# End of a step rearranged on all engines: reciprocals widened on ScalarE, weighted values normalised ahead of the next group's first scores

**Profiler page.** How to read it: one execution, slowest core, us unless ns; L and a number is a source line. 1 busy time by engine, 2 the same in 40 slices (tenths; PEclk the granted TensorE clock), 3 DMA queues, 4 the chain that set the end, 5 groups by cost and what they waited for, 6 DMA issues and landing times. The chain is left out here.

```text
span 673.8 us, 14946 instructions
## 1 busy us (share of the span) xinstructions
PE 597.2 (89%) x4962; PEld 516.6 (77%) x4962; DVE 511.9 (76%) x966; ACT 475.0 (70%) x1534; POOL 471.3 (70%) x347
## 2 busy tenths in 40 slices
PE   3746698989899898989899998989899998999984
PEld 2634587978788797879788797979787887978783
DVE  2466579797988879797878978797979879785422
ACT  2327495959688695959597795959597886959431
POOL 6626577886868597786868695877868695964243
PEclk9756699999999899999999998999999999999998
DMA  5909171543627181634527190634437171810000
GB/s 172 229 6 203 32 188 34 162 91 112 125 92 158 31 188 46 171 79 130 104 94 156 33 216 26 170 70 143 92 111 139 61 173 32 190 31 2 17 18 16
DMA packets 51392, 69.79 MB, mean 104 GB/s; under 512 B 4523, under 2 KB 38852, under 8 KB 47140
## 3 DMA queue, kind: packets, MB, share of 16 engines
q1 hardware_dynamic: 51364, 69.44, 42.7%
HBM read 48.25 MB, written 20.97 MB: 103 GB/s over the span
## 5 line engine op out<-in xcount | busy, mean ns | idle before, releaser
L513 ACT ACTIVATE prob<-prob,minus_max 128x128 f32<-128x128 f32 x512 | 198.0, 396 | 13.4 <-DVE minus_max L746 13.4
L408 POOL TENSOR_TENSOR prob<-prob,neg 128x1024 f32<-128x1024 f32 x64 | 157.7, 2464 | 5.0
L404 POOL TENSOR_TENSOR prob<-adj_t,we 128x1024 f32<-128x1024 f32 x64 | 124.1, 1940 | 30.4 <-PE ps_t L995 25.7
L513 ACT ACTIVATION_READ_ACCUMULATOR prob<-prob,minus_max 128x1 f32 x512 | 100.2, 196 | 0.0
L711 DVE TENSOR_TENSOR prob<-ps_s,prob 128x1024 f32<-128x1024 f32 x48 | 57.8, 1204 | 36.0 <-PE ps_s L936 36.0
L955 PE MATMUL ps<-h_hi,w_hi 128*128 128x256 f32 (+1 forms) x272 | 81.9, 301 | 2.3 <-POOL h_lo L418 2.3
L524 ACT ACTIVATE probT<-ps_t 128x512 f32<-128x512 f32 x128 | 69.0, 595 | 19.4 <-PE ps_t L995 19.4
L746 DVE TENSOR_REDUCE minus_max<-prob 128x8 f32<-128x1024 f32 x64 | 77.8, 1215 | 1.2
L955 PE MATMUL ps<-h_hi,w_lo 128*128 128x256 f32 (+1 forms) x272 | 78.0, 287 | 0.0
L955 PE MATMUL ps<-h_lo,w_hi 128*128 128x256 f32 (+1 forms) x272 | 77.9, 286 | 0.0
L995 PE MATMUL ps_t<-ident,prob 128*128 128x128 f32 x512 | 70.8, 283 | 1.1 <-ACT probT L524 1.1
(11 more groups left out here) (195 smaller groups left out, 1696.5 us busy)
## 6 DMA issues: line engine op xcount, KB each, us to landing
Q<-qk_dram SPq DMA_DIRECT2D x64, 256.0 KB, 4.6
qk_dram<-q_split SPq DMA_DIRECT2D x16, 512.0 KB, 2.8
qk_dram<-k_split SPq DMA_DIRECT2D x16, 512.0 KB, 3.4
K<-qk_dram SPq DMA_DIRECT2D x32, 256.0 KB, 6.9
K<-qk_dram SPq DMA_DIRECT2D x64, 128.0 KB, 7.7
xt<-in_x_dram SPq DMA_DIRECT2D x16, 256.0 KB, 4.5
adj_t<-in_adj_dram SPq DMA_DIRECT2D x16, 256.0 KB, 2.6
xr<-in_x_dram SPq DMA_DIRECT2D x16, 256.0 KB, 2.6
```

Of the source, the lines that this page charges most:

```text
L404: gp.tensor_tensor(prob[:, b], adj_t[:, parity, b].unsqueeze(1).broadcast_to([P, H, P]), we[:, :].unsqueeze(2).broadcast_to([P, H, P]), AL ...
L408: gp.tensor_tensor(prob[:, b], prob[:, b], neg[:, b].unsqueeze(1).broadcast_to([P, H, P]), ALU.add).then_inc(edge_made, 1)
L513: last = nc.scalar.activation(prob[:, b, h], prob[:, b, h], ACT.Exp, bias=minus_max[:, b, h:h + 1], accum_out=sums[:, b, h:h + 1])
```

**Timings so far.**

| what | value |
|---|---|
| time of the profiled execution | 675.62 us |
| its span in the profile | 673.8 us |
| mean granted clock of TensorE | 0.961 of full speed |
| TensorE matmuls busy | 597.2 us, 89% |
| VectorE busy | 511.9 us, 76% |
| ScalarE busy | 475.0 us, 70% |
| GpSimd busy | 471.3 us, 70% |
| row maxima, L746 | 64 of 1215 ns |
| ScalarE idle ahead of `c_hi`, L611 | 74.9 us over 16 |
| TensorE idle ahead of the output projection, L1112 | 23.5 us over 16 |

**Reference program.**

```python
h = relu(layernorm(x))
# layer 0: 8-head attention with a mask and an edge bias
scores = einsum('bhid,bhjd->bhij', q, k) / sqrt(HD) + edge_bias
attn = softmax(where(adj_mask, scores, -inf))
x = x + (attn @ v) @ W_o.T
h = relu(layernorm(x))
# layer 1: two convolutions along the nodes, a message product, a gated unit
c = relu(bn(conv17(relu(bn(conv1(h))))) + h)
A = exp(-dist(h @ w_se.T + b_se));  m = A @ relu(h @ w_msg.T + b_msg)
gi = concat([c, m]) @ w_ih.T + b_ih;  gh = h @ w_hh.T + b_hh
r = sigmoid(gi_r + gh_r);  z = sigmoid(gi_z + gh_z);  n = tanh(gi_n + r * gh_n)
x = x + (1 - z) * n + z * h
```

**Modification.** On ScalarE the reciprocals are widened to `rden_wide` (VectorE did it before), and `ghn` comes ahead of `c_hi`. VectorE takes the last reciprocal inside `even_columns`, multiplies `aT` right after `n_lo`, and takes the end of the convolution, `x2`, `c_lo` and the moments of layer 1 ahead of `add_edge(p, 0)` and `row_max(p, 0)`; the two normalisations change places. TensorE takes the spreading transposes ahead of `pair_taps(3, 6)`, then `weigh(3)`, then the next group's scores, all remaining taps, and the output projection behind them; the transposes of `adj_t` come ahead of those of `xn2`. GpSimd takes `rstd1` after the last edge term instead of after the third.

```diff
--- before.py
+++ after.py
@@ -446,7 +446,7 @@
                     for b in range(G):
                         count(gp, probT_full, t * (2 * G) + (2 * b + 2) if has(t) else 0)
                         edge(t + 1, b, 1 - q)
-                        if b == (1 if isinstance(t, int) and t == -1 else 2) and has(t + 2):
+                        if b == (1 if isinstance(t, int) and t == -1 else G - 1) and has(t + 2):
                             rstd(mv1, ve1, rstd1, moments1, var1_made, rstd1_made, t + 2)
                         if b == 2 and isinstance(t, int) and t == -1:
 
@@ -600,19 +600,25 @@
                     groups(act, nmp_full, l)
                     groups(act, gin_full, l - 1)
                     nc.scalar.activation(n_hi[:, :], ps_nmp, ACT.Copy).then_inc(n_hi_made, 1)
+                if has(t):
+                    groups(act, rden_made, t, G)
+                    groups(act, spread_full, t - 1)
+                    nc.scalar.activation(rden_wide[:, :, :],
+                                         rden[:, :, :].rearrange("p b h -> p (b h)").unsqueeze(2)
+                                         .broadcast_to([P, G * H, HD]), ACT.Copy).then_inc(rden_widened, 1)
                 copy_probT(3)
                 if has(t):
                     groups(act, spread_full, t)
                     groups(act, wo_full, t - 1)
                     nc.scalar.activation(aT[:, :], ps_spread, ACT.Copy).then_inc(spread_made, 1)
                 if has(l):
-                    groups(act, y_made, l)
-                    groups(act, gin_full, l - 1)
-                    nc.scalar.activation(c_hi[:, :], y[:, :], ACT.Relu).then_inc(c_hi_made, 1)
                     groups(act, ghn_full, l)
                     groups(act, rg_made, l - 1)
                     nc.scalar.activation(ghn[:, :], ps_ghn, ACT.Identity,
                                          bias=vec[:, V_HH + 2:V_HH + 3]).then_inc(ghn_made, 1)
+                    groups(act, y_made, l)
+                    groups(act, gin_full, l - 1)
+                    nc.scalar.activation(c_hi[:, :], y[:, :], ACT.Relu).then_inc(c_hi_made, 1)
                 if isinstance(t, int) and t == -1:
                     setup()
                 exp(p, 0)
@@ -717,22 +723,22 @@
 
                 def even_columns():
 
-
-                    if not has(l):
-                        return
-                    groups(dve, even_full, l)
-                    groups(dve, odd_made, l)
-                    V_.tensor_tensor(odd_sub[:, :, :], ps_even, odd[:, :, 1:HALF + 1], ALU.add)
-                    groups(dve, c_lo_made, l - 1)
-                    groups(dve, c_hi_made, l - 1)
-                    V_.tensor_tensor(y_halves[:, :, :, 0], ps_even, odd[:, :, 0:HALF], ALU.add
-                                     ).then_inc(odd_added, 1)
-                    groups(dve, odd_added, l)
-                    groups(dve, res_made, l)
-                    V_.scalar_tensor_tensor(odd_res[:, :, :], odd_sub[:, :, :], minus_scale[:, :],
-                                            res_halves[:, :, :, 1], ALU.mult, ALU.add).then_inc(odd_res_made, 1)
-                    V_.scalar_tensor_tensor(y_halves[:, :, :, 0], y_halves[:, :, :, 0], scale12[:, 1:2],
-                                            res_halves[:, :, :, 0], ALU.mult, ALU.add)
+                    if has(l):
+                        groups(dve, even_full, l)
+                        groups(dve, odd_made, l)
+                        V_.tensor_tensor(odd_sub[:, :, :], ps_even, odd[:, :, 1:HALF + 1], ALU.add)
+                        groups(dve, c_lo_made, l - 1)
+                        groups(dve, c_hi_made, l - 1)
+                        V_.tensor_tensor(y_halves[:, :, :, 0], ps_even, odd[:, :, 0:HALF], ALU.add
+                                         ).then_inc(odd_added, 1)
+                        groups(dve, odd_added, l)
+                        groups(dve, res_made, l)
+                        V_.scalar_tensor_tensor(odd_res[:, :, :], odd_sub[:, :, :], minus_scale[:, :],
+                                                res_halves[:, :, :, 1], ALU.mult, ALU.add).then_inc(odd_res_made, 1)
+                    denominator(t, 3)
+                    if has(l):
+                        V_.scalar_tensor_tensor(y_halves[:, :, :, 0], y_halves[:, :, :, 0], scale12[:, 1:2],
+                                                res_halves[:, :, :, 0], ALU.mult, ALU.add)
 
                 def low_qk(n):
                     if has(p):
@@ -751,15 +757,6 @@
                     if has(g):
                         count(dve, exp_made, g * G + (b + 1))
                         V_.reciprocal(rden[:, b], sums[:, b]).then_inc(rden_made, 1)
-
-                def widen_denominators(g):
-
-                    if has(g):
-                        groups(dve, rden_made, g, G)
-                        groups(dve, spread_full, g - 1)
-                        V_.tensor_copy(rden_wide[:, :, :],
-                                       rden[:, :, :].rearrange("p b h -> p (b h)").unsqueeze(2)
-                                       .broadcast_to([P, G * H, HD])).then_inc(rden_widened, 1)
 
                 if has(l):
                     groups(dve, h2_made, l)
@@ -802,48 +799,46 @@
                     V_.tensor_tensor(out_t[:, q].rearrange("p b n -> p (b n)"), ps_outT,
                                      x2[:, q].rearrange("p b n -> p (b n)"), ALU.add).then_inc(out_made, 1)
                 even_columns()
-                denominator(t, 3)
-                widen_denominators(t)
                 if has(l):
                     groups(dve, n_hi_made, l)
                     groups(dve, gin_full, l - 1)
                     V_.tensor_tensor(n_lo[:, :], ps_nmp, n_hi[:, :].bitcast(F32), ALU.subtract
                                      ).then_inc(n_lo_made, 1)
+                if has(t):
+                    groups(dve, av_full, t, G)
+                    groups(dve, spread_made, t)
+                    V_.tensor_tensor(aT[:, :], ps_av, aT[:, :], ALU.mult).then_inc(aT_made, 1)
                 if has(t + 2):
                     moments_1(t + 2, q)
                 if isinstance(t, int) and t == -1:
                     setup()
-                add_edge(p, 0)
-                if has(t):
-                    groups(dve, av_full, t, G)
-                    groups(dve, spread_made, t)
-                    V_.tensor_tensor(aT[:, :], ps_av, aT[:, :], ALU.mult).then_inc(aT_made, 1)
-                row_max(p, 0)
+                if has(l):
+
+                    groups(dve, conv2_full, l)
+                    groups(dve, odd_res_made, l)
+                    V_.scalar_tensor_tensor(y_halves[:, :, :, 1], ps_pairs, scale12[:, 1:2], odd_res[:, :, :],
+                                            ALU.mult, ALU.add).then_inc(y_made, 1)
                 if has(t):
                     groups(dve, wo_full, t)
                     dve.wait_ge(xr_in, t * 16 + 16)
                     V_.tensor_tensor(x2[:, q].rearrange("p b n -> p (b n)"), ps_wo,
                                      xr[:, :, :].rearrange("p b n -> p (b n)"), ALU.add).then_inc(x2_made, 1)
                 if has(l):
-
-                    groups(dve, conv2_full, l)
-                    groups(dve, odd_res_made, l)
-                    V_.scalar_tensor_tensor(y_halves[:, :, :, 1], ps_pairs, scale12[:, 1:2], odd_res[:, :, :],
-                                            ALU.mult, ALU.add).then_inc(y_made, 1)
-                if has(t):
-                    groups(dve, x2_made, t)
-                    moments(x2[:, q], st2, mv2, stats2, moments2, t, 1)
-                if has(l):
                     groups(dve, c_hi_made, l)
                     groups(dve, gin_full, l - 1)
                     V_.scalar_tensor_tensor(c_lo[:, :], y[:, :], 0.0, c_hi[:, :].bitcast(F32),
                                             ALU.max, ALU.subtract).then_inc(c_lo_made, 1)
-                if has(t + 2):
-                    normalise_1(t + 2, q)
+                if has(t):
+                    groups(dve, x2_made, t)
+                    moments(x2[:, q], st2, mv2, stats2, moments2, t, 1)
+                add_edge(p, 0)
+                row_max(p, 0)
                 if has(t):
                     groups(dve, rstd2_made, t)
                     groups(dve, h2T_full, t - 1)
                     normalise(xn2, x2[:, q], mv2, rstd2, xn2_made)
+                if has(t + 2):
+                    normalise_1(t + 2, q)
                 if has(l):
                     groups(dve, r_tanh_made, l)
                     V_.tensor_scalar(rz[:, 0], rz[:, 0], 0.5, 0.5, ALU.mult, ALU.add).then_inc(r_made, 1)
@@ -1019,13 +1014,13 @@
                 n_parts, c_parts = (n_hi[:, :], n_lo[:, :]), (c_hi[:, :], c_lo[:, :])
 
                 if has(l):
-                    groups(pe, xn2_made, l)
-                    groups(pe, y_made, l - 1)
-                    transposes(ps_h2T, xn2).then_inc(h2T_full, 1)
                     if has(t):
```

(14 more changed lines are left out.)

**Outcome.** Slower: a run takes 6.7% more time than it did.

| | before | after |
|---|---|---|
| time, median | 677.16 us (4 runs, 676.82 to 680.41) | 724.94 us (4 runs, 719.46 to 726.1) |
| ratio to before | 1 | 1.0672, 95% interval 1.0644 to 1.07 |
| profiled execution, its span | 675.62 us, 673.8 us | 726.1 us, 724.3 us |
| mean granted clock of TensorE | 0.961 | 0.893 |
| TensorE busy | 597.2 us | 632.4 us |

The kernel became 6.7% slower. TensorE executes the same 4962 matmuls and is busy 35 us longer. From the page of the kernel after: busy time, then by 40 slices of the span the busy tenths of TensorE (PE) and the tenths of full speed of its granted clock (PEclk). The last row is the clock of the kernel before: it reads 9 in nearly every slice from the sixth on.

The account below looks back on a forecast made before the run. The prediction took a chain through several engines, none full, to set the step: 677.3 + 14 - 2.5 = about 689 us. It forecast 688 us, 8 times in 10 between 673 and 699.

Parts of the forecast that it names:

- TensorE's 1.68 us of idle time ahead of the output projection go away.: TensorE ahead of the output projection: the change removes its 1.68 us idle time; the projection ends near 334.6.
- VectorE reaches the row maxima only behind everything else, and the exponentials start about 1.1 us later.: End of a step on VectorE: `row_max(p, 0)` ends near 339.5, so exponentials start about 1.1 us later than 338.38.
- Tanh, gates and `h2_lo` behind them move by as much.: Behind the next group's exponentials: tanh, gates and `h2_lo` start later by about the same 1.1 us.
- Widening on ScalarE costs nothing.: ScalarE ahead of the last copies: widening the reciprocals fits into its idle time there, at no cost.
- The gates finish more than 2 us earlier than before. That gain stays off the path: TensorE's end of a step: gates finish more than 2 us earlier, but the gain stays off the path.
- Fourteen steps of +1.0 us.: All full steps: fourteen, each +1.0 us, add 14 us to the kernel's time.
- The last steps give back some 2.5 us.: End of the kernel: the last steps, without a next group, give back some 2.5 us.
- The rival named in the prediction: VectorE beside GpSimd: shorter operations, maxima ready by about 337.9, some 0.5 us a step, 670 us; chance 0.22 faster by over 0.5%.

**Why the prediction was wrong.**

The main cause of the measured loss is TensorE's clock, which fell behind waits for row maxima that came too late: it makes 33 of the 48 us. VectorE takes the next group's first row maxima behind nearly everything else at the end of a step. The first exponentials then start 11.03 us behind the last transposes of probabilities instead of 9.88, and TensorE, which has ended the gates early, is idle for 1.31 and 1.77 us close to each other. Its granted clock falls from 1.00 to 0.50, and the next step's first convolution and projections run at half speed. From the low part of layer 1's input (`h2_lo`) to the next last transposes a step takes 23.74 us instead of 21.18. Of the 3.71 us that a step grew, 1.15 are delay and 2.56 the clock. With TensorE's idle stretches filled by repeated matmuls, which compute nothing new, the clock stayed at 1.00 there and the kernel took 691.5 us instead of 724.94; with the edge bias and the row maxima of the next group's first graph alone put back to an earlier place on VectorE, 666.47 us.

The steps of the prediction, one by one:

- *TensorE's 1.68 us of idle time ahead of the output projection go away.* Right: the projection starts 4.96 us behind the last transposes, about the 5 us that the sum had.
- *VectorE reaches the row maxima only behind everything else, and the exponentials start about 1.1 us later.* Right in mechanism and size, 1.15 us. The sum of durations in the new order held to 0.1 us, as no operation on that chain ran long.
- *Tanh, gates and `h2_lo` behind them move by as much.* Right: 6.17 us from first exponential to `h2_lo` in both kernels.
- *Widening on ScalarE costs nothing.* The trace bears this out: 0.64 us there, and ScalarE is still idle 0.63 us before it copies the last probabilities. VectorE had taken up to 2.37 us for it.
- *"The gates finish more than 2 us earlier than before. That gain stays off the path", and so a step costs the delay and no more, +1.0 us.* This is the step that failed. The gates did end 2.4 us earlier (TensorE's last gate matmul starts 11.2 us behind the last transposes instead of 13.6), and no time was won by that. But TensorE then waited 1.31 and 1.77 us for the late chain, and what these waits do to its clock was put at nothing, as if everything behind `h2_lo` still took 21.2 us. It took 23.7 us, 2.56 us a step that the sum did not have. With the waits filled by repeats it took 21.2 us again, and the kernel ran 691.5 us, near the 688 predicted; the clock made the other 33 us. The early gates are a part of this and not the whole: with TensorE alone back in its old order the clock still fell in every step, for about half as long.
- *Fourteen steps of +1.0 us.* The working gave about 1.1 us and the sum took 1.0; its total of about 689 us and the forecast of 688 differ by 1 us. Neither matters beside the clock.
- *The last steps give back some 2.5 us.* They did not: the last step with layer 1 took 35.3 us from `h2_lo` to `h2_lo` against 34.3 before, and 34.2 with the clock held up by the repeats.

The rival named in the prediction, that VectorE's operations run shorter and the maxima are ready by 337.9, did not occur: they were ready 11.0 us behind the last transposes, which on the scale of the kernel before is 339.5. Its time of 670 us is near what the change gives with the row maxima taken early (666.47 us, step 36.9 us). The earlier gates can count for something once the exponentials do not wait for the maxima.

The Trainium skill, "TensorE: Matmul & The Clock Gate", in "HAM oscillation — how this bites in real kernels", says of a matmul kernel that its waits between bursts of matmuls bring the clock down again and again, so that each burst starts at the low level. This trace agrees, with one fall in each of the steady steps; the waits of the page are for DMA and last some 3 to 5 us, while here 1.31 and 1.77 us on a chain of engines came ahead of each fall. Its section "Back-to-back issue gap" gives the gap of an isolated matmul by a formula; for 512 columns it comes, as an estimate, to 427 ns at the low level and 216 ns at the high one. The trace shows 0.43 us (369.55 to 369.98), and 0.24 us before (345.62 to 345.86).

What decides whether the clock falls behind such a wait stays open. With the row maxima late in the otherwise unchanged kernel the exponentials started 3.4 us later than before, yet the clock fell in only three of 13 steps (727.15 us, one run), though TensorE had the same three waits of 1.0, 1.4 and 1.8 us in all of them. With TensorE's program alone put back to its old order the clock fell in every step, for about half as long, and the kernel took 728.88 us.

**What to carry to other kernels.**

When a reordering makes TensorE finish early and wait for a chain on other engines, ask in the windows behind that wait what clock the next matmuls get; behind two waits of under 2 us each, the slow clock cost 2.56 us on top of the delay in each step here. In a pipeline whose next stage opens with a reduction on one engine (here the row maxima), that reduction goes ahead of work that only the far end of the step needs: its place alone was worth 58 us here (724.94 against 666.47). A repeat of harmless matmuls in the idle stretches is a cheap run that tells the clock apart from the wait.

**What the runs showed of the hardware.**

In the kernel after, two idle stretches of TensorE of 1.31 and 1.77 us, with 1.2 us of work between them, came ahead of a fall to half clock in every steady step. The clock fell during the second of them and stayed low until some 6 us after the start of `h2_lo`, while TensorE was busy without a break from 0.7 us after that start on.

Equal waits did not always do the same. In the kernel before, a wait of 1.68 us came in every step, and the clock fell at its end in two of 13. With the row maxima late in the otherwise unchanged kernel, waits of 1.0, 1.4 to 1.5 and 1.7 to 1.8 us came in every step, more than the 1.31 and 1.77 us of the kernel after, and the clock fell in three of 13.

The operation `c_lo` on VectorE, 128x512 with two inputs in SBUF, took 0.68 us in the kernel after, where GpSimd had just ended its edge term. It took 2.11 us with the row maxima late in the otherwise unchanged kernel, where it began 0.83 us into an edge term of 2.40 us, and ended 0.54 us behind it. In the kernel before it began 0.44 us ahead of the end of an edge term, took 0.99 us and ended 0.55 us behind it. The Trainium skill, "SBUF — State Buffer", section "SBUF: two separate sides", states that a VectorE operation with two SBUF inputs and a GpSimd operation that reads SBUF shut each other out for a whole instruction. The rows agree, but for 0.1 us: behind GpSimd's end the operation needed 0.54 to 0.55 us, less than the 0.68 us that it takes alone.
